# q and k of a vision tower computed by row, split in bf16 parts and sent through device memory into stacked slots

**Trace summary.** One profiled execution on the slowest core, in us unless ns is written; L12 is line 12 of the kernel. 1 busy time (PEld: TensorE's weight loads), 2 busy tenths in 40 slices (PEclk: granted clock), 3 DMA queues, 4 the chain that ended last, 5 costly groups with the idle time before them and its releaser, 6 DMA issues.

```text
span 542.0 us, 11386 instructions
## 1 busy us (share of the span) xinstructions
PE 471.7 (87%) x4044; PEld 373.4 (69%) x4044; DVE 422.2 (78%) x1096; ACT 295.7 (55%) x498; POOL 168.6 (31%) x250
## 2 busy tenths in 40 slices
PE   1990165969999999999999999999999999998897
PEld 1990143546868787777778687878686868675796
DVE  5460258697999999999999999999999999975212
ACT  0320022627576766767576767676757585755212
POOL 5777320123232332324141414141413232313200
PEclk9996558779999999999999999999999999999999
DMA  7554690000000000000000000000000000000000
GB/s 177 116 141 85 150 292 6 2 2 1 2 15 5 14 8 12 14 3 15 0 15 0 15 0 15 0 15 1 14 1 14 1 14 3 15 3 15 15 21 7
DMA packets 12614, 16.86 MB, mean 31 GB/s; under 512 B 2594, under 2 KB 11608, under 8 KB 12360
## 3 DMA queue, kind: packets, MB, share of 16 engines
q1 hardware_dynamic: 10104, 13.61, 9.5%
q0 software_dynamic: 1424, 2.07, 2.0%
q10 hardware_dynamic: 1056, 0.79, 0.6%
HBM read 11.47 MB, written 3.15 MB: 27 GB/s over the span
## 4 chain that ended last, share of the span: by engine, by line
PE 55%; DVE 15%; POOL 15%; issue 12%; DMA 1%; ACT 1%; POOLq 0%; DVEq 0%; SPq 0%; ACTq 0%
PE PS L959 48%; POOL gath L388 6%; DVE xn L880 4%; DVE negmax L709 2%; POOL sc_n L433 2%; PE PS L1292 2%; POOL part L426 2%; POOL stack L287 2%; PE PS L1134 2%; PE PS L1283 1%; DVE stack L843 1%; PE PS L1146 1%; DVE o_sb L720 1%; DVE r_p L698 1%; POOL aw_sb L372 1%
## 5 line engine op out<-in xcount | busy, mean ns | idle before, releaser
L959 PE MATMUL PS<-qk 96*128 96x256 bf16 (+1 forms) x768 | 116.4, 280 | 10.7 <-DMA qk<-shiftT 5.3
L709 DVE TENSOR_REDUCE negmax<-PS 128x4 f32<-128x1024 f32 x96 | 115.1, 1218 | 5.4 <-PE PS L959 2.9
L487 ACT ACTIVATE probs<-PS 128x1024 f32<-128x1024 f32 x96 | 93.9, 1032 | 27.1 <-PE PS L959 26.8
L959 PEld LDWEIGHTS PS<-qk 96*128 96x128 bf16 (+1 forms) x768 | 70.2, 99 | 43.7 <-issue 26.4
L959 PE MATMUL PS<-xnT,mw_sb 96*128 96x250 f32 x384 | 93.3, 375 | 0.7 <-ACT xnT L555 0.7
L959 PEld LDWEIGHTS PS<-xnT,mw_sb 96*128 96x128 f32 x384 | 67.5, 190 | 7.5 <-ACT xnT L555 1.2
L959 PE MATMUL PS<-mw_sb,hid 128*128 128x192 f32 x384 | 71.8, 332 | 0.3 <-issue 0.3
L477 ACT ACTIVATE hid<-PS,mb_sb 128x250 f32<-128x250 f32 x96 | 45.0, 469 | 47.2 <-PE PS L959 47.1
L959 PEld LDWEIGHTS PS<-mw_sb,hid 128*128 128x128 f32 x384 | 61.3, 190 | 2.2 <-issue 0.4
L404 POOL TENSOR_TENSOR sc_q<-sc_q,neg_half 128x2 f32<-128x2 f32 x16 | 12.8, 803 | 158.8 <-DVE sc_q L771 158.8
L959 PE MATMUL PS<-probs,vals 128*32 128x256 f32 x768 | 52.6, 392 | 4.6 <-DVE h_all L853 4.3
(11 more groups left out here) (163 smaller groups left out, 699.0 us busy)
## 6 DMA issues: line engine op xcount, KB each, us to landing
aw_sb<-in_aw SPq DMA_DIRECT2D x2, 2880.0 KB
out<-o_sb SPq DMA_DIRECT2D x16, 96.0 KB, 3.3
out<-o_sb SPq DMA_DIRECT2D x16, 91.5 KB
mw_sb<-in_mw SPq DMA_DIRECT2D x2, 576.0 KB
hid<-in_x SPq DMA_DIRECT2D x1, 768.0 KB, 7.5
zall<-aw_sb ACTq DMA_DIRECT2D x2, 384.0 KB
zall<-h_all SPq DMA_DIRECT2D x16, 36.0 KB
gath<-in_x,idx_sb POOLq DMA_INDIRECT x32
```

The costliest lines, as they stand in the source:

```text
L487: nc.scalar.activation(probs[:, u % 4, :, :, :].rearrange("p a c n -> p (a c n)"), PS[:, 2 * (u % 2):2 * (u % 2) + 2, :].rearrange("p a n ...
L709: V.tensor_reduce(negmax[:, 2 * u:2 * u + 2, :], PS[:, 2 * (u % 2):2 * (u % 2) + 2, :].rearrange("p a (c n) -> p a c n", c=NC), AX.X, ALU. ...
L959: return T.matmul(o_, l, r, start=first, stop=final)
```

**Old kernel.**

| | before |
|---|---|
| time, median of 3 (lowest to highest) | 542.96 us (540.73 to 543.7) |
| span of the profiled execution (its own time is not listed apart) | 542.0 us |
| PE, TensorE matmuls, busy | 471.7 us, 87% |
| PEld, weight loads, busy | 373.4 us, 69% |
| DVE, VectorE, busy | 422.2 us, 78% |
| ACT, ScalarE, busy | 295.7 us, 55% |
| POOL, GpSimd, busy | 168.6 us, 31% |
| DMA in the sixth of 40 slices (67.8 to 81.3 us) and the seventh | 292 and 6 GB/s |
| two loads of expert weights (`aw1_sb`, `aw2_sb`) | 2880 KB each |

**Computes.**

```python
# 16 images 3x64x64 -> 256 tokens x 192 channels, 12 heads of 16
h = tok_ref(x, ...)                                # patches of 1, 2, 4 pixels in Hilbert order, linear interpolation, one fusing matmul
h = h + attn_ref(_layernorm(h), w_qkv, g_qkv, w_proj, g_proj)
return h + ffn_ref(_layernorm(h), ...)             # 6 class tokens to pairs of experts, 250 patch tokens to one MLP of 768

def bitlinear(x, w, g):                            # both weights of the attention
    xn = rmsnorm(x, g)
    scale = 127 / max(|xn|) per token              # tokens rounded to integers of 8 bits
    return (round(xn * scale) / scale) @ ternary(w).T

def attn_ref(x, ...):
    q, k, v = heads(bitlinear(x, w_qkv, g_qkv))
    attn = softmax(q @ k.T * 16 ** -0.5)
    return bitlinear(attn @ v, w_proj, g_proj)
```

**Change tried.** q and k of an image are computed with channels on partitions, 128 rows a block, with the weights' columns permuted. The tokens' scale is broadcast over partitions by two transposes (`fbc`) and multiplied in by VectorE. ScalarE makes the first bf16 part, GpSimd the second and third. Each part goes to device memory (`parts`) and twelve DMAs a step load it into the slots of `qk`. The stack, its copies, transposes and PSUM copies are gone. `front` becomes `fa` (tokens, layer norm and integers of image t + 2) and `fb` (q, k, v of image t + 1), and the loop begins one step earlier. The order of work on every engine is set anew, the row maxima among it, and the second layer norm's last operation has another form.

```diff
-            return 0 <= t < B, t + 1 < B, 1 <= t <= B, t >= 2
+            return 0 <= t < B, t + 2 < B, 0 <= t + 1 < B, 1 <= t <= B, t >= 2
...
# sync
+            def slots(buf, side, which, of):
+                src = parts[which, 64 * side:64 * side + 64, :].rearrange("(d h) x -> d (h x)", h=4)
+                for slot in range(6):
+                    if of[slot] == which:
+                        sp.dma_start(qk[buf][D * slot:D * (slot + 1), side, :, :].rearrange("p h n -> p (h n)"), src)\
+                          .then_inc(rows, 16)
...
+                if fb:
+                    wait_alone(sp, rows, at(1), 192)
+                    for j in range(3):
+                        wait_alone(sp, part_done[j], at(2))
+                        sp.dma_start(parts[j], part[j].rearrange("p b n -> p (b n)")).then_inc(part_out[j], 16)
+                        if j == 0:
+                            wait_alone(sp, scoresT[U - 1], at(0))
+                            wait_alone(sp, part_out[0], at(2), 16)
+                            slots(1 - par, 0, 0, Q_PART)
+                            slots(1 - par, 1, 0, K_PART)
                 if attn:
                     wait_alone(sp, scoresT[U - 1], at(-1))
                     wait(sp, shift_c, at(1))
                     sp.dma_start(qk[par][96:98, 0, :, :], shiftT[:, :]).then_inc(shift_rows, 16)
+                if fb:
+                    for j in (1, 2):
+                        wait_alone(sp, part_out[j], at(2), 16)
+                        slots(1 - par, 0, j, Q_PART)
+                        slots(1 - par, 1, j, K_PART)
...
# gpsimd
+                if fb:
+                    wait_alone(pool, rest_done, at(2))
+                    wait_alone(pool, part_out[1], at(1), 16)
+                    pool.tensor_scalar(part[1], qs, 1.0, 0.0, ALU.mult, ALU.add).then_inc(part_done[1], 1)
+                    wait_alone(pool, part_done[1], at(2))
+                    wait_alone(pool, part_out[2], at(1), 16)
+                    pool.tensor_tensor(part[2], qs, part[1], ALU.subtract).then_inc(part_done[2], 1)
...
# vector: ahead of the maxima 1 to 5, and between them, work that stood behind all six
-                for u in range(U):
-                    row_max(u)
+                row_max(0)
+                if back:
+                    wait(dve, o_t, at(0))
...
+                    V.tensor_tensor(o[:, :, :, :], ov[:, :, :, 0:D],
+                                    recip[:, :, :].unsqueeze(3).broadcast_to([128, NC, H, D]), ALU.mult).then_inc(o_sbd, 1)
+                if fb:
+                    scaled(0, 6, (0, 1))
+                    scaled(1, 7, (2,))
+                row_max(1)
...
+                row_max(2)
...
+                    V.tensor_tensor(qs, qs, part[0], ALU.subtract).then_inc(rest_done, 1)
...
-                        last = V.tensor_scalar(xn[:, c, :], hr[:, c, :], mv_n[:, c, 0:1], sc_n[:, 1, c:c + 1],
-                                               ALU.subtract, ALU.mult)
+                        last = V.scalar_tensor_tensor(xn[:, c, :], hr[:, c, :], mv_n[:, c, 0:1],
+                                                      sc_n[:, 1, c:c + 1].broadcast_to([128, C]), ALU.subtract, ALU.mult)
                     last.then_inc(xn_done, 1)
-                    for w in range(1, U):
-                        if w not in BY_ACT:
-                            copy_stack(w)
+                if fa:
...
+                    rounded(at(3), q_steps, sc_q, u_q, r_q)
...
# tensor, one step
                 score(0)
                 score(1)
+                outputs_by_token()
+                if fb:
...
+                    for b in range(NB):
...
+                        for k in range(KC):
+                            last = mm(PS[:, 6 if b < 2 else 7, N * (b % 2):N * (b % 2 + 1)], wq[:, k, 128 * b:128 * (b + 1)],
+                                      iT_q[:, k, :], k == 0, k == KC - 1)
...
                 hidden(0)
...
                 score(2)
+                hidden(1)
+                score(3)
                 hidden(2)
...
+                score(4)
+                hidden(3)
+                score(5)
+                hidden(4)
                 hidden(5)
-                if attn:
-                    outputs_by_token()
-                transpose_shift()
...
                     ffn_out(0, 0, NF)
-                    ffn_out(1, 0, 2)
+                transpose_shift()
+                if ffn:
+                    ffn_out(1, 0, 5)
+                projection_in()
                 score_t(0)
                 score_t(1)
+                projection()
                 if ffn:
-                    ffn_out(1, 2, 5)
-                    score_t(2)
...
+                    ffn_out(1, 5, NF).then_inc(f2, 1)
+                score_t(2)
+                score_t(3)
...
                 weighted(0)
                 score_t(4)
-                if attn:
-                    projection_in()
                 score_t(5)
...
                 weighted(1)
...
-                                    last = T.transpose(PSb[0:96, STACK_BANK[w], col:col + 128], stack[:, side, c, 2 * w + hh, :],
-                                                       identb[:, :])
...
+                if fa:
+                    wait(pe, q_int, at(3))
...
+                    for c in range(NC):
+                        T.transpose(PS[:, 6, N + 128 * c:N + 128 * (c + 1)],
+                                    sc_q2[par][:, 6, c:c + 1].broadcast_to([128, 128]), ident[:, :])
+                    transpose_ints(6, i_q).then_inc(q_t, 1)
+                weighted(2)
```

More of the change, by code:

```diff
@@ L46 @@
 ZR = T1 + T2
-PARTS = 6
+NB = H // 4
+Q_PART = (0, 0, 0, 1, 1, 2)
+K_PART = (0, 1, 2, 0, 1, 0)
 EPS = 1e-5
@@ L105, in vit_tower @@
         mv_q = sb("mv_q", [128, NC, 2])
[L106 to L110, removed]
+        sc_q2 = [sb(f"sc_q{i}", [128, 8, NC]) for i in range(2)]
+        fbc = sb("fbc", [128, N])
+        room = sb("room", [128, 2048])
+        qs = room[:, 0:NB * N].rearrange("p (b n) -> p b n", b=NB)
+        part = [room[:, NB * N + NB * N // 2 * j:NB * N + NB * N // 2 * (j + 1)].bitcast(BF16)
+                .rearrange("p (b n) -> p b n", b=NB) for j in range(3)]
+        parts = nc.dram_tensor("parts", (3, 128, NB * N), BF16, kind="Internal").ap()
         qk = [sb(f"qk{i}", [98, 2, H, N], BF16) for i in range(2)]
@@ L165, in vit_tower @@
         x1_sb = hid[:, :, :].rearrange("p f n -> p (f n)").rearrange("p (k n) -> p k n", k=X1)
-        hot_flat = stack[:, :, :, :, :].rearrange("p s c h n -> p (s c h n)").bitcast(F32)
-        hot = [hot_flat[:, X1 * 128 * i:X1 * 128 * (i + 1)].rearrange("p (k n) -> p k n", k=X1) for i in range(2)]
+        hot = [room[:, X1 * 128 * i:X1 * 128 * (i + 1)].rearrange("p (k n) -> p k n", k=X1) for i in range(2)]
         row_i = flat3[:, 2400:2400 + HOT * 128].bitcast(I32)
@@ L215, in vit_tower @@
         q_pow, q_int, q_t, q_tc = sem("q_pow"), sem("q_int"), sem("q_t"), sem("q_tc")
[L216 to L219, removed]
+        qk_ps, v_ps, v_sb = sems("qk_ps", 2), sem("v_ps"), sem("v_sb")
+        fbc_c, qs_done, rest_done = sem("fbc_c"), sems("qs_done", 2), sem("rest_done")
+        part_done, part_out = sems("part_done", 3), sems("part_out", 3)
+        rows = sem("rows")
         o_t, o_rec, o_sbd = sem("o_t"), sem("o_rec"), sem("o_sbd")
@@ L264, in steps @@
         def steps(eng, body):
-            for t in range(-1, LOOP):
+            for t in range(-2, LOOP):
                 body(At(eng, t), t, t % 2)
-            with eng.Fori(LOOP, B - 2, 2) as i:
+            with eng.Fori(LOOP, B - 3, 2) as i:
                 seen = {}
@@ L280, in has, with place @@
         def has(t):
-            return 0 <= t < B, t + 1 < B, 1 <= t <= B, t >= 2
[L284 to L295, removed]
+            return 0 <= t < B, t + 2 < B, 0 <= t + 1 < B, 1 <= t <= B, t >= 2
+        def place(h):
+            return h % 4 * NB + h // 4
+        PV_BANK = (6, 6, 5)
         @block.sync
@@ L419, in body @@
                     pool.tensor_scalar(i_p[:, :, :], r_p[:, :, :], -MAGIC, 1.0, ALU.add, ALU.mult).then_inc(p_int, 1)
[L420 to L430, removed]
+                if fa:
+                    wait(pool, q_steps[1], at(3))
+                    pool.tensor_tensor(sc_q[:, 1, :], sc_q[:, 0, :], neg_half[:, :], ALU.pow).then_inc(q_pow, 1)
                 if back:
@@ L503, in body @@
                     load_table(ACT.Gelu)
[L504 to L508, removed]
+                gelu(0)
+                if fb:
+                    wait(act, qs_done[0], at(2))
+                    wait_alone(act, qs_done[1], at(2))
+                    wait_alone(act, part_out[0], at(1), 16)
+                    nc.scalar.copy(part[0], qs).then_inc(part_done[0], 1)
+                gelu(1)
+                if fa:
+                    wait(act, tok_t, at(3))
+                    wait(act, h_ps, at(2))
                     nc.scalar.copy(tok_inT[:, :], PS[:, 7, 0:N]).then_inc(tok_c, 1)
+                gelu(2)
```

(171 more changed lines are left out.)

247 lines of the change are left out of this document (107 added, 140 removed).

**Effect.** New time over old: 1.0594, so slower.

The kernel with the change takes 574.59 us (median; 574.01 to 575.61), against 543.33 us (540.73 to 543.96) beside it: 1.0594 times as long, 95% interval 1.0565 to 1.0622. The profiled execution took 574.01 us, its span is 572.3 us.

A forecast was written before the change was run, and what follows sets the result against it. The prediction took TensorE to bound the steady state, busy 25.36 of 26.00 us. It summed 543 us, 7 for waits over the images and 6 for the start to 556 us, range 526 to 574.

The forecast's parts named there:

- The start's term: Image 0's q and k queue behind 5.76 MB of expert weights, then cross device memory twice: about +6 us.
- The image's term: Newly uncovered waits on TensorE bring each image to 26.0 to 27.0 us against 26.07: about +7 us over 15 images.
- TensorE's floor: Per image, removing stack transposes (2.99 us) and adding two broadcast transposes (about 0.2 us) leaves TensorE about 23.3 us.
- the division of the attention's output: In each image the first hidden tile waits for this division on TensorE: 0.5 us.
- the last gelu: In each image the FFN's second product starts straight after the last gelu's input: 0.6 us of waiting.
- The integers: Their chain ends behind layer norm and `xn` on VectorE, wanted before the last weighted sum: 0 to 1 us more.
- The load of the shift's rows: With transposes and copy 0.30 + 0.37 + 2.14 us, covered by some 1.3 us of matmuls: about 1.6 us of waiting.
- The traffic hides: After the start, the 1.8 MB an image through device memory should hide.
- the crossings: At the start, image 0's parts cross device memory twice after the weights; with that queueing, about +6 us.
- The strongest way to the other side: Waits overlap and only 1 us an image stays: 24.3 us an image, about 523 us; chance of faster 0.33.

**Why the prediction had the side right and the size wrong.**

The forecast was slower, 556 us within 526 to 574; measured were 574.59 us. Two steps of it failed. The start's term, two crossings of device memory behind the expert weights for about 6 us, was mis-sized: the start cost 14.1 us. And the drain, from the last image's first row maximum to the end, stood in the sum at nothing, without a reason: it cost 9.9 us. The image's term held. The kernel became slower by 5.9%, some 31 us, through three losses that the trace separates: 14.1 us at the start, 6.2 us over the images, and 9.9 us in the drain. The main cause is the order of work, on TensorE and in the DMA queue: two microseconds of TensorE an image were saved, and each image then spent 3.4 us on waits that the new order left uncovered; the first image's parts stood in line; the last image's projection stood behind work that nobody waited for. The shown parts: moving the expert weights out of the first image's way gave 566.8 us, the old order in the drain 567.63 us, the integers' transposes behind the last weighted sum 561.82 us, waiting for each hidden tile by itself 561.62 us, and all four together 532.12 us, 1.8% faster than the kernel before the change. The change's arithmetic was sound; its schedule gave the gain back. One loss is not of the order alone: the way of the first image's q and k through device memory, which no run shortened, kept the first mark 7.1 us later even in the kernel of 532.12 us (88.3 against 81.2 us).

Point by point:

- *TensorE's floor falls to about 23.3 us an image.* Right in the number: 23.35 us busy. But the prediction's own terms don't give it: 25.36 us busy, less 2.99 for the stack's transposes, plus 0.2 for the two broadcasts, is 22.6 us. 23.3 comes out only from the whole distance of 26.07 us, in which TensorE also waited. Its busy time fell by 2.0 us and not by 2.8; the two broadcasts took 0.43 us, and where the rest lies isn't shown. That the number came out is partly luck.
- *Waits give back what is saved, 26.0 to 27.0 us an image, +7 us in all.* Right: 26.71 us an image, +6.2 us. Two terms were near: the division of the attention's output 0.45 us (0.5 forecast), the last gelu 0.65 us (0.6). The integers took 1.35 us, more than the 0 to 1 us forecast. The load of the shift's rows cost 0.6 us, not 1.6: the expected 1.3 us of matmuls beside it were 1.9 us and four transposes. A wait for ScalarE's exponentials, 0.3 us, wasn't foreseen. The sum, 3.35 us against 2.7 to 3.7, held because these errors cancel, which is luck in part. That these are waits in program order and no deeper limit was shown by taking two of them away: 1.06 and 0.89 us an image, and 1.95 us together.
- *The traffic hides.* Right: with the bytes of the parts cut to a sixth, 19 instead of 73 GB/s in all, the image kept its 26.70 us.
- *The start grows by about 6 us.* The direction was right and the size failed: 14.1 us. The forecast had the parts stand behind the expert weights until about 81 us and then cross device memory twice, to the end of the stacked q and k at about 87 us. Its first half came out: the first part's write, issued at 71.9 us, landed only at 81.6 us (9.75 us against 1.87 us with the weights moved). The Trainium skill, "DMA: Bandwidth & Descriptors", section "Queues, rings and completion order", says that descriptors of one queue are consumed in ring order on each DMA engine; the trace agrees, with these two durations. The second half, the crossings, is the term that was mis-sized. From that landing the queue, which runs in program order too, took another 12.5 us: six loads at 0.3 to 0.4 us each to issue, the other two parts' writes (3.63 us, though the parts had been ready since 76.1 us), six more issues, and 3.81 us to the last landing. With the weights out of the way the start still came 6.2 us later than before the change, which is about what had been forecast for the weights and the crossings together.
- *Nothing was said of the drain.* This is the step that was missing: the sum ended at the sixteenth image. The diff took the special order of the step without attention away, in TensorE's and in VectorE's program, and 9.9 us more passed from the last image's first row maximum to the end. The order shows in one wait: TensorE stood 4.4 us for the last image's layer norm, and 0.4 us with the old order put back. The clock shows in the matmuls: the last 236 took 32.88 us instead of 30.13, and the four transposes ahead of them 1.10 us instead of 0.66, 3.2 us in all. The granted clock, 1.00 until then, was 0.81 and 0.68 over the two stretches of 10 us from 525 us on, a mix of the levels of 2.4 and 1.2 GHz; in the first of them TensorE was busy for only 5.06 us, at its waits for the last image's projection and layer norm. With the old order the 236 matmuls took 30.14 us, but the clock fell elsewhere, for 3.4 us (24 matmuls in 8.67 us, 5.30 us with the same order at full clock), and 4.5 us came back. An estimate from these durations, with the clock's part taken off both drains: of the 9.9 us some 3.2 are the clock's, some 4.6 the order's, and some 2.1 neither's. In the kernel with all four parts the clock held and the drain took 70.9 us, 1.1 us more than before the change.
- *The strongest way to the other side, 1 us of waits an image and 523 us,* was open, but not to the kernel as written: with two of the waits taken away, the weights moved and the drain's old order, an image took 24.76 us (24.3 forecast for this way) and the kernel 532.12 us.

The range failed by 0.6 us at its upper end: start and drain were 8 and 10 us above their terms in the sum.

**What to carry to other kernels.**

A pipelined kernel has three times, not one: the way to the first image's mark, the distance between marks, and the way from the last mark to the end. Sum all three for a change, since steps at the ends run through the same code with half of its work gone and their waits bare. Here the work taken from an engine that runs in program order was worth nothing until other work covered the waits that came up; a list of that engine's waits, by line, told which to fill, and the two that were filled added up, 1.06 and 0.89 us an image. And a small transfer on the way to the first result must not stand behind a large one that is wanted at the end.

**What the runs showed of the hardware that wasn't expected.**

A cast of 24 elements a partition on VectorE (`shift`) took 0.22 us in the kernel before and 0.82 us after the change. In the trace after the change it starts while GpSimd runs the subtraction of the third part, and ends as that ends. The lines are GpSimd's subtraction, the cast beside it, the cast of the kernel before, and the cast of the first image after the change, for which GpSimd stood idle:

```profile
317.20 1.64 POOL L437 TENSOR_TENSOR room<-room 128x768 bf16<-128x768 f32 x1 [0.28 <-POOL room L434]
```

```profile
318.09 0.82 DVE L806 CAST shift<-negmax 128x24 bf16<-128x24 f32 x1
```

```profile
323.80 0.22 DVE L744 CAST shift<-negmax 128x24 bf16<-128x24 f32 x1
```

```profile
105.35 0.22 DVE L806 CAST shift<-negmax 128x24 bf16<-128x24 f32 x1
```

317.20 + 1.64 is 318.84 us, and the cast ends at 318.91 us. Of the 16 casts of this trace the 14 beside that subtraction took 0.80 to 0.82 us, and the two without it, the first image's and the last's, 0.22 us.
Also, the granted clock near the end wasn't a property of the amount of work: with the same work in the last two steps it fell in one place, in another, or not at all. The order of the drain by itself doesn't say where. From 515 to 525 us it was 1.00 in the kernel with the change and 0.83 in the kernel whose parts moved a sixth of their bytes and whose drain has the same order. Each kernel has one trace, so how much two executions of one kernel differ isn't shown.
